# A decoder layer on one core: the attention pipeline's weighing, projection and row transposes regrouped by rounds, values copied by two engines, context loaded from another queue

**Profile.** One profiled execution on the slowest core, in us unless ns is written; L12 is line 12 of the kernel. 1 busy time (PEld: TensorE's weight loads), 2 busy tenths in 40 slices (PEclk: granted clock), 3 DMA queues, 4 the chain that ended last, 5 costly groups with the idle time before them and its releaser, 6 DMA issues.

```text
span 219.4 us, 4738 instructions
## 1 busy us (share of the span) xinstructions
PE 175.8 (80%) x1760; PEld 127.0 (58%) x1760; DVE 151.2 (69%) x288; ACT 131.7 (60%) x237; POOL 90.8 (41%) x127
## 2 busy tenths in 40 slices
PE   7950968576877687869696499999999999999940
PEld 4620636153454355546464378888888888888830
DVE  4792075084495868686489544999997899777781
ACT  3540524827366556655896275888878788888500
POOL 7469505708638495342571699960000020000020
PEclk9995596799799999999999669999999999999995
DMA  4267500212312221000030025700004701000001
GB/s 132 80 167 135 141 3 0 55 30 66 107 28 54 62 64 38 3 0 3 0 99 0 0 61 182 241 3 0 0 0 153 235 1 34 14 3 0 1 0 48
DMA packets 16310, 12.29 MB, mean 56 GB/s; under 512 B 2920, under 2 KB 12944, under 8 KB 16288
## 3 DMA queue, kind: packets, MB, share of 16 engines
q1 hardware_dynamic: 15728, 11.80, 19.2%
q10 hardware_dynamic: 560, 0.20, 0.4%
HBM read 10.91 MB, written 0.56 MB: 52 GB/s over the span
## 4 chain that ended last, share of the span: by engine, by line
PE 53%; DVE 18%; POOL 8%; SPq 6%; issue 6%; ACT 4%; DMA 3%; DVEq 0%; POOLq 0%; ACTq 0%
PE probsT_ps L940 13%; DVE rsum L1099 6%; PE scores_ps L923 6%; PE scores_ps L925 6%; PE scores_ps L924 6%; PE dve_ps L940 5%; POOL xn L1434 5%; PE scores_ps L736 4%; DVE probs L1092 3%; DMA ctx_sb<-in_ctx 3%; SPq L347 2%; POOL rstd L1429 2%; SPq L327 2%; PE act_ps L770 2%; DVE h_lo L1186 2%
## 5 line engine op out<-in xcount | busy, mean ns | idle before, releaser
L574 ACT ACTIVATE probs<-scores_ps,bias_cols 128x512 f32<-128x512 f32 x64 | 44.3, 694 | 18.4 <-PE scores_ps L925 16.1
L1186 DVE TENSOR_TENSOR h_lo<-probs,h_hi 128x512 fp32r<-128x512 f32 x64 | 43.4, 718 | 15.0 <-ACT h_hi L566 14.8
L566 ACT CAST h_hi<-probs 128x512 fp32r<-128x512 f32 x64 | 38.0, 622 | 0.0
L1071 DVE TENSOR_REDUCE top<-scores_ps 128x16 f32<-128x1024 f32 (+1 forms) x16 | 17.3, 1080 | 29.9 <-PE scores_ps L694 20.4
L1479 POOL TENSOR_TENSOR rstd<-ve,neg_half 128x2 f32<-128x2 f32 (+1 forms) x3 | 2.8, 924 | 65.2 <-DVE ve L1225 65.2
L923 PE MATMUL scores_ps<-y2T_hi,w_hi 128*128 128x512 f32 x64 | 26.9, 420 | 0.0
L925 PE MATMUL scores_ps<-y2T_hi,w_lo 128*128 128x512 f32 x64 | 26.0, 407 | 0.0
L924 PE MATMUL scores_ps<-y2T_lo,w_hi 128*128 128x512 f32 x64 | 26.0, 406 | 0.0
L521 ACT ACTIVATE probs<-probs 128x1024 f32<-128x1024 f32 (+1 forms) x16 | 15.2, 949 | 11.1 <-DVE probs L1092 11.1
L940 PE MATMUL probsT_ps<-h_hi,w_hi 128*128 128x512 f32 (+1 forms) x48 | 18.4, 384 | 0.5 <-DVE h_lo L1186 0.5
L940 PE MATMUL probsT_ps<-h_lo,w_hi 128*128 128x512 f32 (+1 forms) x48 | 18.0, 374 | 0.0
(11 more groups left out here) (181 smaller groups left out, 371.7 us busy)
## 6 DMA issues: line engine op xcount, KB each, us to landing
vals<-gates_dram SPq DMA_DIRECT2D x16, 256.0 KB, 4.5
raw_sb<-in_L_xattn_e_w SPq DMA_DIRECT2D x8, 256.0 KB, 3.0
x_sb<-in_L_xattn_e_w SPq DMA_DIRECT2D x8, 256.0 KB, 2.9
res<-in_x SPq DMA_DIRECT2D x8, 64.0 KB
ctx_sb<-in_ctx SPq DMA_DIRECT2D x2, 256.0 KB, 5.7
spread<-keysT SPq DMA_DIRECT2D x32, 16.0 KB
out<-x_sb SPq DMA_DIRECT2D x8, 64.0 KB
x_sb<-in_x SPq DMA_DIRECT2D x1, 256.0 KB, 3.1
```

What stands on the lines that cost most here:

```text
L566: nc.scalar.copy(h_hi[:, n % (2 * FC), :], h_raw[:, n % 4, :]).then_inc(h_hi_ready, 1)
L574: nc.scalar.activation(h_raw[:, n % 4, :], up_bank(n), ACT.Gelu, bias=bias_cols[:, i:i + 1]).then_inc(gelu_ready, 1)
L1071: nc.vector.tensor_reduce(top[:, t % 2, :].rearrange("p (a h) -> p a h", a=2), score_view(t), AX.X, ALU.max).then_inc(max_ready, 1)
L1186: nc.vector.tensor_tensor(h_lo[:, slot, :], h_raw[:, n % 4, :], h_hi[:, slot, :].bitcast(F32), ALU.subtract).then_inc(h_lo_ready, 1)
```

**Old kernel.**

| | before |
|---|---|
| median of 3 runs | 220.01 us (219.36 to 221.9) |
| profiled execution | 221.15 us, span 219.4 us |
| PE busy | 175.8 us (80%) |
| DVE busy | 151.2 us (69%) |
| ACT busy | 131.7 us (60%) |
| POOL busy | 90.8 us (41%) |
| granted TensorE clock, mean | 0.928 |
| chain that ended last | PE 53%, DVE 18%, POOL 8%, SPq 6%, issue 6%, ACT 4%, DMA 3% |

**Task.**

```python
# x, encoder_output: 16 sequences of 64 tokens, D = 128, 16 heads of 8
x = layernorm(x + attn(x, x, x, causal=True)) * g1 + b1
x = layernorm(x + attn(x, encoder_output, encoder_output, causal=False)) * g2 + b2
x = layernorm(x + moe(x)) * g3 + b3
# attn: Q, K, V products, scores = QK/sqrt(8), softmax, probs @ V, @ wo + bo
# moe: router softmax over 8 experts, top 2, softmax of the two weights;
#      every expert is computed for all tokens: gelu(x @ w1 + b1) @ w2 + b2
```

**Modification.**

- `weigh` writes to `dve_ps` for all pairs, the bank of `project`; before it wrote to the second half of the even rounds' scores bank, except for the last pair. `scores` no longer waits for `mixed_ready`.
- `project` stands at the end of its round on TensorE, not at the head; `residual` is last in VectorE's round, `mix` comes behind `shift`.
- The transposes of the normalised rows, and `yT`, come a round later (odd rounds, `turned`).
- The self-attention's values are copied half by ACT, half by DVE. The context's source transposes and keys, T 1 0 and K 1 0, come a round later (3 and 4, not 2 and 3), the second values in round 5, not 4.
- The context is loaded by ACT's queue after round 0's exponential, not by SP's behind some thirty other loads. The residual rows come in two parts, and the self-attention's last keys are spread around them.
- Round order of ACT in odd rounds: exponential, then copies and `yT`. The drain behind round 15 is reordered on TensorE.

```diff
-                ("T", 0, 1, "act", 0), ("V", 0, 0, "dve", None), ("K", 0, 1, "act", 1),
-                ("T", 1, 0, "act", 2), ("K", 1, 0, "act", 3), ("V", 0, 1, "act", 4),
+                ("T", 0, 1, "act", 0), ("V", 0, 0, "both", None), ("K", 0, 1, "act", 1),
+                ("T", 1, 0, "act", 3), ("K", 1, 0, "act", 4), ("V", 0, 1, "both", 5),
...
         def turned(t):
-            return max(0, (t - 3) // 2)
+            p = (t - 5) // 2
+            return p if t % 2 == 1 and 0 <= p < PAIRS else None
...
+        def turned_count(t):
+            return max(0, (t - 4) // 2)
...
-        def mix_bank(p):
-            return dve_ps if p == PAIRS - 1 else scores_ps[:, 0, 1, :]
...
             def w1_leading(t):
-                e = t - 2
+                e = t - 3
...
+            def load_context(i):
+                half = TILES // 2
+                act.dma_start(ctx_sb[:, i * half:(i + 1) * half, :], ctx_tok[:, i * half:(i + 1) * half, :]).then_inc(src_in[1][i], 16)
...
-                probsT_copy(t)
-                if t < UNITS - 1:
+                if t % 2 == 0:
+                    probsT_copy(t)
+                    exponentials(t)
+                else:
+                    exponentials(t)
+                    if t == 1:
+                        side_read(OPEN_V)
+                    probsT_copy(t)
                     yT_copy(t)
-                exponentials(t)
+                if t == 0:
+                    load_context(0)
+                    load_context(1)
...
@@ def scores @@
-                if t >= 4 and slot == 0:
-                    pe.wait_ge(mixed_ready, (t - 2) // 2)
...
@@ def weigh @@
-                if p == PAIRS - 1:
-                    pe.wait_ge(summed_ready, PAIRS - 1)
-                else:
-                    pe.wait_ge(shifted, t)
...
+                    pe.wait_ge(summed_ready, p)
+                o = dve_ps
...
             for t in range(UNITS):
-                project(t)
                 scores(t)
...
                 probs_transpose(t)
+                project(t)
...
-                if t < UNITS - 1:
-                    xn_transpose(t)
+                xn_transpose(t)
...
+            probs_transpose(UNITS)
+            project(UNITS)
+            logits(10)
+            logits(11)
             up(0)
-            project(UNITS)
             up(1)
-            probs_transpose(UNITS)
             up(2)
+            weigh(UNITS + 1)
             up(3)
-            xn_transpose(UNITS)
+            xn_transpose(UNITS + 1)
             up(4)
-            weigh(UNITS + 1)
             up(5)
+            project(UNITS + 2)
             up(6)
             up(7)
-            project(UNITS + 2)
             down(0)
-            xn_transpose(UNITS + 2)
+            xn_transpose(UNITS + 3)
...
@@ vector: the rounds @@
-                residual(t)
                 maximum(t)
                 side_stage(t)
+                shift(t)
                 mix(t)
-                shift(t)
...
+                residual(t)
```

More of the change, by code:

```diff
@@ L190, in build_decoder_layer @@
             sem("lnp_in"), sem("bo0_in"), sem("bias_in"), sem("small_in"), sem("bias_done"), sem("offset_ready"), sem("bo_ready"))
-        rows_in, vals_cleared = sem("rows_in"), [sem(f"vals_cleared{i}") for i in range(2)]
+        rows_in, bo1_in, vals_cleared = [sem(f"rows_in{i}") for i in range(2)], sem("bo1_in"), [sem(f"vals_cleared{i}") for i in range(2)]
         biasT_ready = sem("biasT_ready")
@@ L198, in build_decoder_layer @@
         consts, warm_ready = sem("consts"), sem("warm_ready")
-        pro_ready, pro_act, pro_dve = sem("pro_ready"), sem("pro_act"), sem("pro_dve")
+        pro_ready, pro_act, vals_act, vals_dve = sem("pro_ready"), sem("pro_act"), sem("vals_act"), sem("vals_dve")
         spread_act, spread_dve, spread_pool = sem("spread_act"), sem("spread_dve"), sem("spread_pool")
@@ L280, in read_count, with await_side @@
         def read_count(n):
-            who = side[n][3]
-            return (pro_act if who == "act" else pro_dve), sum(o[3] == who for o in side[:n + 1])
+            return pro_act, sum(o[3] == "act" for o in side[:n + 1])
+        def await_side(pe, n):
+            if side[n][3] == "both":
+                count = sum(o[3] == "both" for o in side[:n + 1])
+                pe.wait_ge(vals_act, count)
+                pe.wait_ge(vals_dve, count)
+            else:
+                pe.wait_ge(*read_count(n))
         def product(what, a, part):
@@ L289, in side_of @@
             return next((n for n, o in enumerate(side) if o[4] == rnd), None)
-        B1_ROUND = TILES + 3
-        OFFSET_ROUND = 3
-        ROUTED = {13: (8,), 14: (9,), 15: (10, 11)}
+        B1_ROUND = TILES + 4
+        OFFSET_ROUND = 2
+        ROUTED = {14: (8,), 15: (9, 10, 11)}
         VPART = NSEQ // 2
@@ L330, in load_w, with load_x @@
                 sp.dma_start(wqkvo[a, n][:], att[a]["w" + n]).then_inc(w_in[a, n], 16)
-            def load_src(a, i):
-                dst, src = ((x_sb, x_tok), (ctx_sb, ctx_tok))[a]
-                sp.dma_start(dst[:, i * half:(i + 1) * half, :], src[:, i * half:(i + 1) * half, :]).then_inc(src_in[a][i], 16)
+            def load_x(i):
+                sp.dma_start(x_sb[:, i * half:(i + 1) * half, :], x_tok[:, i * half:(i + 1) * half, :]).then_inc(src_in[0][i], 16)
             sp.dma_start(x_sb[:, 0, :], x_tok[:, 0, :]).then_inc(tile0_in, 16)
@@ L339, in _ @@
             column("bq0", sa["bq"]).then_inc(col_in["bq0"], 16)
-            load_src(0, 1)
+            load_x(1)
             load_w(0, "v")
@@ L344, in _, with load_rows @@
             sp.dma_start(bc["bo0"][:], sa["bo"].partition_broadcast(P)).then_inc(bo0_in, 16)
-            for i in range(TILES):
-                q, l = i // 2, i % 2
-                sp.dma_start(res[:, 0, i, :], x_half[q, l]).then_inc(rows_in, 16)
+            def load_rows(part):
+                for i in range(part * TPC, (part + 1) * TPC):
+                    sp.dma_start(res[:, 0, i, :], x_half[i // 2, i % 2]).then_inc(rows_in[part], 16)
+            load_rows(0)
             column("bv1", ca["bv"]).then_inc(bv_in[1], 16)
             load_w(1, "o")
+            sp.dma_start(bc["bo1"][:], ca["bo"].partition_broadcast(P)).then_inc(bo1_in, 16)
+            load_w(1, "k")
+            column("bk1", ca["bk"]).then_inc(col_in["bk1"], 16)
             def load_expert(i):
@@ L372, in spread_keys @@
                     sp.dma_start(keys_bd[r, s % 2, h % HP, :, :], keysT[r, a, part * 8:part * 8 + 8, :]).then_inc(keys_in[s], 16)
-            load_expert(0)
-            load_expert(1)
             for n in range(2):
@@ L381, in _ @@
                     sp.dma_start(bc["b0"][:], ln[0][1].partition_broadcast(P)).then_inc(lnp_in, 16)
[L382 to L386, removed]
+            load_expert(0)
+            load_rows(1)
+            load_expert(1)
             load_w(1, "v")
@@ L426, in side_read @@
                 what, a, part, who, _ = side[n]
-                if who != "act":
-                    return
                 act.wait_ge(pro_ready, n + 1)
@@ L434, in side_read @@
                     act.wait_ge(vals_zeroed[part], 1)
-                    for j in range(GH):
+                    for j in range(GH // 2):
                         for kh in range(2):
                             ins = nc.scalar.copy(*early_values(n, j, kh))
-                    ins.then_inc(pro_act, 1)
+                    ins.then_inc(vals_act, 1)
                 elif what == "V":
@@ L482, in yT_copy @@
             def yT_copy(t):
-                p = projected(t)
+                p = turned(t)
                 if p is not None:
@@ L487, in yT_copy @@
                     if p == 0:
-                        act.wait_ge(lnp_in, 16 * 7)
+                        act.wait_ge(lnp_in, 16 * 6)
                     nc.scalar.activation(yT[:, n, 2 * q * P:(2 * q + 2) * P], act_ps[:, 0:2 * P], ACT.Identity,
@@ L551, in _ @@
                     queries(t)
-                probsT_copy(t)
-                if t < UNITS - 1:
+                if t % 2 == 0:
+                    probsT_copy(t)
+                    exponentials(t)
+                else:
+                    exponentials(t)
+                    if t == 1:
+                        side_read(OPEN_V)
+                    probsT_copy(t)
                     yT_copy(t)
-                exponentials(t)
+                if t == 0:
+                    load_context(0)
+                    load_context(1)
                 w1_leading(t)
+            probsT_copy(UNITS)
             router_exp(0, 0)
@@ L577, in gelu @@
                     leading(n - 1)
-            probsT_copy(UNITS)
             gelu(0)
             gelu(1)
-            yT_copy(UNITS)
+            yT_copy(UNITS + 1)
             gelu(2)
@@ L590, in _ @@
             leading(7)
-            yT_copy(UNITS + 2)
+            yT_copy(UNITS + 3)
             router_exp(0, 1)
@@ L717, in scores @@
                 if t >= 2 and side_of(t - 1) is not None:
```

(75 more changed lines are left out.)

**Estimate beforehand.** The prediction took order, not a full engine, to bound the attention rounds: TensorE's context wait, then each pair's loop. It summed 220 - 7 - 5.5 - 3 + 1 = 205.5, said as 206 us, range 199 to 214.

**Effect.** The kernel now needs 7.6% less time.

| | before | after |
|---|---|---|
| median | 220.16 us (219.36 to 221.9, 4 runs) | 203.55 us (202.42 to 205.12, 4 runs) |
| profiled span | 219.4 us | 201.0 us |

The ratio is 0.9241, with a 95% interval of 0.915 to 0.9332: 16.6 us less. The profiled spans differ by 18.4 us, not 16.6, as the profiled execution of before took 1.0 us more than the median and that of after 0.8 us less.

A forecast was written before the change was run, and what follows sets the result against it.

The forecast's parts named there:

- The context, 7 us: TensorE's 7.69 us wait in round 2 for the context, issued behind SyncE's long list; nearly all goes, 7 us.
- The cross-attention, 5 to 6 us: Cross-attention pairs: the 10.8 us loop opens, leaving load of about 9.4 us a pair; 5 to 6 us over four pairs.
- The self-attention, 3 us: Self-attention rounds: gain counted as only 3 us, since round 8 may wait for keys.
- the halved copies: Self-attention's value copies, 2.98 us on ACT at one go, halved and run on two engines; part of the 3 us.
- Round 8's wait for the keys: Keys of rounds 8 on: 16 transfers, 10.79 us to issue, behind w1's first remainder, now later; round 8 may wait.
- The drain, 1 us longer: Behind the last attention round: about as long, expert steps unchanged; moving the row transposes later costs about 1 us.

**Why the prediction was right, and which terms were off.**

The forecast was 206 us, with a range of 199 to 214, and the kernel took 203.55 us, a ratio of 0.9241 to before. The direction was right, and the total lay in the range. The forecast gain was the sum of 7 us for the context, 5.5 us for the waits of each pair in the cross-attention, 3 us in the self-attention, less 1 us in the drain (the drain is the work behind the last attention round).

**The main cause.** The row transposes come a round later. Before, TensorE went through its list in order and stood at the transposes of the normalised rows until VectorE and GpSimd had done them; the next scores and the next weighing stood behind, so that a pair took 10.8 us though no engine was full. With projection and residual at the head of the round and the transposes a round later the kernel took 201.83 us (0.9252); with the transposes put back into the projection's round as well, 209.79 us (0.962) and 11.1 us a pair: 8.1 us hang on that one place in the list, with the projection at the head. Most of it lies in the cross-attention, 38.0 us against 32.1 from the start of VectorE's row maximum in round 8 to that in round 15. The second cause is the context's load: put back on SyncE's queue, with all else as changed, 7.4 us come back (209.47 us, 0.9576). The two are not to be added up. The context's load alone, on the kernel before, gave a ratio of 0.9827, and the whole change without the later transposes and the projection's new place 0.962: some 4.6 us between them belong to the rest of the change (the shared bank, `mix` behind `shift`, the reordered loads and side products), which wasn't told apart.

**The context, 7 us: near, and in part by luck.** The forecast was that TensorE's wait of 7.69 us would nearly all go. The row maximum of round 3 comes 8.6 us earlier. That mark doesn't show the load's worth, as moving the context's transposes behind round 3's scores already frees it: with the new order and the context still on SyncE's queue it starts at 18.09 us, against 18.66 in the whole change. The load's own worth is what comes back without it, and the term was sized as if it stood alone. Put on ScalarE's queue in the kernel before, the context gave only 1.7%, since TensorE then stood 3.52 us for wk, the weights of the context's keys and the next load in SyncE's list. It is worth 7.4 us where the change also moves wk up and takes the other waits away; and not all of this is shown to be the wait, as 1.8 us of it were lost before TensorE came to the context, at a lower granted clock.

**The cross-attention, 5 to 6 us: the mechanism was right, the size was wrong.** The forecast was 9.4 us a pair, from the load that is left when the loop is open, over four pairs. Where no other wait falls, pairs take less: 8.0 us (between the divisions at 54.42 and 62.44 us) and 8.75 us (75.01 and 83.76 us). But one takes 12.6 us (62.44 to 75.01), by the trace since GpSimd's list for the pair ends with clearing the values: ScalarE waits 3.89 us for them, TensorE behind it 3.06 us for the queries. The forecast had no such wait; the mean of the three is 9.8 us. From round 8's maximum to round 15's the gain was 36.7 - 34.5 = 2.2 us. With projection and residual back at the head of the round TensorE stood only 0.19 us there, and the same stretch took 32.1 us, 4.6 less than before.

**The self-attention, 3 us: too small.** It gave 7.6 us from round 3's maximum to round 8's (35.8 us before, 28.2 us after); by round 7's it was 10.4 us (27.2 and 16.8), of which the wait for the keys took 2.8 back. The prediction used the 10.8 us turn of the cross-attention for the loop, but here a turn had been 15.7 and 13.1 us (divisions at 29.82, 45.51 and 58.57 us). Part of those turns was TensorE's clock: from 34 to 45 us of the kernel before the granted clock was 0.69, and its scores at 41.49 us took 1.96 us, where 1.09 is the time at full clock. The projection's place counted here, too: with projection and residual at the head the stretch to round 7 took 21.7 us, with the transposes put back as well 24.1 us (one trace each). The 5.0 us between 16.8 and 21.7 don't show in the whole time, as the faster kernel then stood 5.53 us for the keys. The forecast gave the halved copies a part in this term; with each copy back on one engine the kernel took 201.9 us (0.9262), no difference.

**Round 8's wait for the keys: right.** The prediction said that the keys' spread, behind the first remainder of w1, might hold round 8. TensorE stood 5.53 us there. With the spread issued ahead of the load of expert 4's weights that stand was gone, and round 15 was 4.1 us earlier; the kernel took 199.0 us (0.9127).

**The drain, 1 us longer: wrong, and of no weight.** From round 15's maximum to the end it was 119.6 us before and 119.6 us after. The transposes that come later there wait for nothing; the stand moved to the last projection, 3.90 us for the division, where 3.37 us had stood at the transposes.

So the total is better than its terms, and that is partly luck. By the two traces, whose spans differ by 18.4 us, the forecast gain was 4.6 us too little for the self-attention, 3.3 us too much for the cross-attention, 1.6 us too little by round 3 and 1.0 us too little in the drain; the first two nearly cancel.

**What to carry to other kernels.**

On an engine that runs its list in order, put an instruction that needs a long chain over other engines behind enough other work that the chain is done when it is reached; measure the turn of the loop, and then find in each stage which wait ends last. When such a loop is opened, what had slack becomes the limit: here a spread of keys queued behind a load that waited for something else, and the tail of GpSimd's list. A load moved to another queue is worth its wait only if the next load in the old queue is in time too. And a change that makes no difference to the whole time may still be worth something: a later wait can absorb it, as the wait for the keys did with the projection's place.

**What the runs showed of the hardware.**

A stand can cost more than itself. Before round 8's scores in after, TensorE stood 5.53 us, and then the same product of 16 matmuls took 1.96 us (start 44.80) where rounds without such a stand show 1.09 us, and the values' product behind it 1.97 us where round 5 shows 1.15. The lines of after, in order:

```profile
25.94 1.15 PE L653 MATMUL scores_ps<-wv,srcT 128*64 128x64 f32 x32
...
34.15 1.09 PE L756 MATMUL scores_ps<-spread,qT 64*32 64x512 f32 x16
...
46.69 1.97 PE L653 MATMUL scores_ps<-wv,srcT 128*64 128x64 f32 x32
...
50.83 1.09 PE L756 MATMUL scores_ps<-spread,qT 64*32 64x512 f32 x16
```

The windows of after around the two stands (PE, PEld, DVE, ACT and POOL busy, then the granted clock, the DMA's share and GB/s):

```profile
44.80:50.30 5.50, 5.50 (x59) 3.72 (x60) 2.45 (x2) 1.55 (x4) 0.00 (x0) 0.56 0.44 147
50.30:55.00 4.70, 4.39 (x112) 2.83 (x110) 4.00 (x8) 3.23 (x6) 2.53 (x4) 1.00 0.15 28
...
98.75:103.00 4.25, 4.25 (x12) 3.57 (x13) 4.01 (x16) 1.62 (x3) 1.15 (x3) 0.50 0.02 4
```

Behind the first stand the granted clock is 0.56, mostly the lower level of 1.2 GHz, and then 1.00, the upper of 2.4 GHz; about 1.7 us are lost on the two products. Behind the 3.90 us stand of the drain it is 0.50: in the timeline of after the expert products of 128x512 follow each other by 0.43 us there, and from 104.37 us on by 0.22 to 0.24 us. The Trainium skill, "TensorE: Matmul & The Clock Gate", Part 1, names two states, 1.2 GHz after idleness and 2.4 GHz after sustained work. This trace agrees, with spacings of 0.43 and 0.23 us.

Not every stand has this price. TensorE stands 1.85 us before the transposes of the probabilities at 16.1 to 16.2 us in after and in the two kernels with the projection at the head. From 15 to 21 us the granted clock is 1.00 in after and 0.72 in the other two, and the product of 8 matmuls behind the stand takes 1.06 us in after and 1.94 in the others.
